# Own tiles for the signs of w3 and another VectorE order in the pairs of strips; a ring of eight slots in the first nine tiles of Wo

## The diff under test

Three things. (1) The sign of a w3 strip goes to one of two fp8 tiles of its own, in which VectorE then makes the ternary value in place; before, it shared the tile `sb` and the counters with the strips of w1 and w2, and there was one fp8 tile. Both ternaries of a pair's w3 strips are made in the next pair, right after sum_u2(m, 0); before, the first was made late in its own pair and the second there. (2) VectorE's order in a pair: the additions of the signs and s12, s34 move behind other work, s12 and s34 to the last third of the pair; ScalarE puts the sign of the first w3 strip between its two passes over the second strip. The tiles s1 and s2 are single ones now. (3) The ring of the 512 KB pieces has eight slots, not four, in the first nine tiles of Wo, with five pieces in each of these tiles and three in the later ones (four in each before). VectorE takes its pieces after norm2, none of them ahead of x1_tile, and ScalarE takes its pieces ahead of the copy of the third bank. Beside these the first three later x tiles are loaded after more casts of wv.

```diff
@@ class Pieces
-            gamma(("b", i), "ADAD")
+            gamma(("b", i), "ADADA" if i < 9 else "ADA")
...
-            sl = (n - lo + 4) % 8 if lo <= n <= hi else n % 4
+            if lo <= n <= hi:
+                sl = (n - lo + 4) % 8
+            elif lo2 <= n <= hi2:
+                sl = (8, 9, 10, 11, 0, 1, 2, 3)[(n - lo2) % 8]
+            else:
+                sl = n % 4
@@ tiles
+        ring += [f32(CS + 4096 * n, 1024) for n in range(4)]
...
-        wsum = [[b16(w + 2048 * k, 1024) for k in range(3)] for w in (WS0, WS1)]
+        s1_t, s2_t = b16(WS0, 1024), b16(WS0 + 2048, 1024)
+        s4_t = [b16(w + 4096, 1024) for w in (WS0, WS1)]
...
-        w3t = f8(W3T, 2048)
+        w3t = [f8(W3T, 2048), f8(WS1, 2048)]
@@ sync, load_strip: the slot of a strip of w3 is free
-                    sp.wait_ge(c_q, SC.signs[SC.rows[p]])
+                    sp.wait_ge(w_q, SC.rows[p][1] + 1)
@@ gpsimd
-                    pool.wait_ge(r_act, (2, 4, 6)[i - 1])
+                    pool.wait_ge(r_act, (5, 7, 8)[i - 1])
...
-                for k in Q3_AT.get(m - 1, [])[1:]:
-                    store_w3(k)
-                for k in Q3_AT.get(m, [])[:1]:
+                for k in Q3_AT.get(m - 1, []):
                     store_w3(k)
@@ scalar
+            def sign3(k):
+                n = SC.n[("w", k)]
+                act.wait_ge(s_ld[SC.slot[n]], 16 * SC.use[n])
...
+                after(act, w_st[k % 2], 16 * (k // 2))
+                act.activation(w3t[k % 2], cring[SC.slot[n]], AF.Sign, bias=thr[:, 4:5],
+                               saturate=False).then_inc(w_sgn, 1)
...
                 if i < NT:
+                    use_pieces(("b", i))
                     copy_o(i, 2)
-                    use_pieces(("b", i))
                     copy_o(i, 3)
...
                 if m + 1 < NPAIR:
-                    signs(("q", 2 * m + 3))
+                    signs(2 * m + 3, 0)
                 if w3:
-                    signs(("w", w3[0]))
+                    sign3(w3[0])
+                if m + 1 < NPAIR:
+                    signs(2 * m + 3, 1)
                 sigmoid(m, 1, 2)
                 sigmoid(m, 0, 0)
                 sigmoid(m, 1, 0)
                 if w3:
-                    signs(("w", w3[1]))
+                    sign3(w3[1])
@@ vector, tiles of Wo
-                if i < NT:
-                    use_pieces(("b", i), 0, 1)
-                else:
+                if i == NT:
                     threshold(1, 4, 2)
                 x1_tile(i - 1)
...
-                    use_pieces(("b", i), 1)
+                    use_pieces(("b", i))
                     stat_o(i, 2)
@@ vector, pairs
                 sum_u2(m, 0)
-                for k in Q3_AT.get(m - 1, [])[1:]:
-                    ternary(("w", k))
-                if m + 1 < NPAIR:
-                    add_signs(("q", 2 * m + 2))
+                for k in Q3_AT.get(m - 1, []):
+                    ternary(k)
                 sum_u2(m, 1)
-                if m + 1 < NPAIR:
-                    add_signs(("q", 2 * m + 3))
-                    s12(m + 1)
+                if more:
+                    add_signs(2 * m + 2)
                 sum_u3(m, 0)
                 out22(m, 0)
-                if m + 1 < NPAIR:
-                    s34(m + 1)
                 hidden(m, 1, 2)
                 hidden(m, 0, 0)
+                if more:
+                    add_signs(2 * m + 3)
                 out21(m, 0)
+                hidden(m, 1, 0)
                 abs_sum(m, 0, 1)
-                hidden(m, 1, 0)
                 sum_u3(m, 1)
                 out22(m, 1)
-                for k in Q3_AT.get(m, [])[:1]:
-                    ternary(("w", k))
+                if more:
+                    s12(m + 1)
                 hidden(m, 1, 3)
+                if more:
+                    s34(m + 1)
                 out12(m, 0)
```

More of the change, by code:

```diff
@@ L117, in __init__ @@
         hi = max(n for r in range(44) for n in self.at.get(("u", r), []))
-        self.last_wide = hi
-        seen, last = [0] * 8, [None] * 8
+        lo2 = min(n for i in range(9) for n in self.at[("b", i)])
+        hi2 = max(n for i in range(9) for n in self.at[("b", i)])
+        self.last_wide, self.last_wide2 = hi, hi2
+        seen, last = [0] * 12, [None] * 12
         self.slot, self.use, self.prev = [], [], []
         for n in range(len(self.rows)):
-            sl = (n - lo + 4) % 8 if lo <= n <= hi else n % 4
+            if lo <= n <= hi:
[4 more added lines that the diff above has]
+                sl = n % 4
             seen[sl] += 1
@@ L225, in __init__ @@
         for row in self.rows:
-            if row[0] in "qw":
+            if row[0] == "q":
                 c += 1
@@ L355, in build_nc @@
         cs_ld = sem("cossin_ld")
-        r_ld = [sem(f"ring_ld{n}") for n in range(8)]
+        r_ld = [sem(f"ring_ld{n}") for n in range(12)]
         r_act, r_dve = sem("ring_act"), sem("ring_dve")
@@ L381, in build_nc @@
         w_s1, w_s2, c_w = sem("w_s1"), sem("w_s2"), sem("c_w")
-        w_st = sem("w3_st")
+        w_sgn, w_q = sem("w_sgn"), sem("w_q")
+        w_st = [sem(f"w3_st{n}") for n in range(2)]
         w_ld = [sem(f"w3_ld{n}") for n in range(6)]
@@ L419, in load_piece @@
                 if p is None:
-                    if sl >= 4:
+                    if sl >= 8:
+                        sp.wait_ge(t_o, 64)
+                        sp.wait_ge(t_st, 60)
+                        sp.wait_ge(t_nd, 64)
+                        sp.wait_ge(a_fin, NU)
+                    elif sl >= 4:
                         sp.wait_ge(a_xn, NT)
@@ L459, in load_strip @@
                     else:
-                        sp.wait_ge(b_u, 8)
-                        sp.wait_ge(b_cp, 8)
+                        sp.wait_ge(r_act, PC.cnt[PC.last_wide2]["A"])
+                        sp.wait_ge(r_dve, PC.cnt[PC.last_wide2]["D"])
                 elif SC.rows[p][0] == "g":
@@ L491, in _ @@
             sp.wait_ge(h_st[1], 16 * 20)
-            sp.wait_ge(c_sgn, 2 * NHC + NHC)
+            sp.wait_ge(c_sgn, 2 * NHC)
+            sp.wait_ge(w_q, NHC)
             sp.wait_ge(c_g3[0], 44 - 18)
@@ L498, in load_w3 @@
                 sp.dma_start(out=w3q[:, lo:hi], in_=w3f[lo:hi].rearrange("h p o -> p h o")).then_inc(w_ld[n], 16)
-            sp.wait_ge(w_st, 16 * NHC)
+            sp.wait_ge(w_st[0], 16 * NHC // 2)
+            sp.wait_ge(w_st[1], 16 * NHC // 2)
             sp.wait_ge(c_u, done_u(NPAIR - 1, 5, 1))
@@ L549, in store_w3 @@
             def store_w3(k):
-                pool.wait_ge(c_q, SC.signs[("w", k)])
-                pool.dma_start(out=w3f[k], in_=w3t).then_inc(w_st, 16)
+                pool.wait_ge(w_q, k + 1)
+                pool.dma_start(out=w3f[k], in_=w3t[k % 2]).then_inc(w_st[k % 2], 16)
             for m in range(1, NPAIR + 1):
@@ L787, in weights @@
                 qa, qb = qop[m % 2]
-                s1, s2, s4 = wsum[m % 2]
-                return {1: qa[:, 0:1024], 2: qa[:, 1024:2048], 3: s4, 4: qb[:, 1024:2048], 5: s1, 6: s2,
+                return {1: qa[:, 0:1024], 2: qa[:, 1024:2048], 3: s4_t[m % 2], 4: qb[:, 1024:2048], 5: s1_t, 6: s2_t,
                         7: qb[:, 0:1024]}[prod]
@@ L990, in evict2, with signs @@
                              hv(bank16(((5, 6) if i < 15 else (3, 7))[half]))).then_inc(b_xnt, 1)
[L992 to L1000, removed]
+            def signs(k, part=None):
+                n = SC.n[("q", k)]
+                m = k // 2
+                w = m % 2
+                if part != 1:
+                    act.wait_ge(s_ld[SC.slot[n]], 16 * SC.use[n])
                     if k % 2 == 0 and m < 2:
@@ L1006, in signs @@
                         act.wait_ge(c_u, end_u(m - 2))
-                    dst = qop[m % 2][k % 2]
-                else:
[L1009 to L1016, removed]
+                    act.activation(qop[m % 2][k % 2], cring[SC.slot[n]], AF.Sign, bias=thr[:, 2 * w:2 * w + 1])
+                if part != 0:
+                    after(act, c_q, k)
+                    act.activation(sb, cring[SC.slot[n]], AF.Sign, bias=thr[:, 2 * w + 1:2 * w + 2]).then_inc(c_sgn, 1)
+            def sign3(k):
+                n = SC.n[("w", k)]
+                act.wait_ge(s_ld[SC.slot[n]], 16 * SC.use[n])
+                if k == 0:
+                    act.wait_ge(g_thr, 3)
+                after(act, w_st[k % 2], 16 * (k // 2))
+                act.activation(w3t[k % 2], cring[SC.slot[n]], AF.Sign, bias=thr[:, 4:5],
+                               saturate=False).then_inc(w_sgn, 1)
             for b in range(4):
@@ L1026, in _ @@
                 if i in (12, 14, 16):
-                    signs(("q", (i - 12) // 2))
+                    signs((i - 12) // 2)
                 if i < NT:
@@ L1074, in _ @@
             sigmoid0(0, 0)
-            signs(("q", 3))
+            signs(3)
             evict2(15)
@@ L1084, in _ @@
                 if m + 1 < NPAIR:
-                    signs(("q", 2 * m + 2))
```

(34 more changed lines are left out.)

## The program it belongs to

```python
x = x + _layernorm(attn(_layernorm(x), Wq, Wk, Wv, Wo))     # linear attention, 16 heads, 4 KV heads
x = x + _layernorm(ffn(_layernorm(x), w1, w2, w3))

def _quantize(w):                       # used by every product of the ffn
    gamma = jnp.mean(jnp.abs(w))
    return jnp.clip(jnp.round(w / (gamma + EPS)), -1.0, 1.0)
def _bitlinear(x, w):
    return jnp.matmul(x, _quantize(w).T)
x1 = _bitlinear(x, w1)                  # w1, w2: (5632, 2048)
x2 = _bitlinear(x, w2)
hidden = jax.nn.sigmoid(x1) * x2
return _bitlinear(hidden, w3)           # w3: (2048, 5632)
```

## Where the time went without the edit

| what | value |
|---|---|
| time, median of 3 (lowest to highest) | 2532.85 us (2530.87 to 2691.69) |
| the profiled execution: its time, its span on the slowest core | 2546.83 us, 2545.3 us |
| PE busy, VectorE (DVE) busy, ScalarE (ACT) busy, of the span | 94%, 56%, 46% |
| stage of Wo (485 to 775 us): PE busy, granted clock | 252.20 of 290 us, 0.95 |
| pairs without strips of w3 (806 to 1292 us): PE busy, clock | 481.59 of 486 us, 1.00 |
| pairs with strips of w3 (1292 to 1871 us): PE busy, clock | 535.44 of 579 us, 0.97 |
| a ScalarE pass over a strip (L1016), VectorE's addition (L1320), the ternary of a w3 strip (L1325) | 1998, 1225, 2346 ns |
| landing of a 1 MB strip after its issue: w1, w2, w3 | 6.0, 6.1, 6.5 us |

### Its profile

One profiled execution on the slowest core, in us unless ns is written; L12 is line 12 of the kernel. 1 busy time (PEld: TensorE's weight loads), 2 busy tenths in 40 slices (PEclk: granted clock), 3 DMA queues, 4 the chain that ended last, 5 costly groups with the idle time before them and its releaser, 6 DMA issues.

```text
span 2545.3 us, 34088 instructions; the slowest of 8 cores (2518.2 to 2545.3 us)
## 1 busy us (share of the span) xinstructions
PE 2396.9 (94%) x11414; PEld 1091.4 (43%) x11414; DVE 1436.3 (56%) x1982; ACT 1183.1 (46%) x1451; POOL 99.4 (4%) x159
## 2 busy tenths in 40 slices
PE   4999999988899999999998999998999999999998
PEld 2444444444344444444443444443444444444443
DVE  5578978666667676776666667766652111111111
ACT  4667877754465546455455555555540111011011
POOL 1000000000000000000000000000000000000000
PEclk9999999999899999999999999999999999999999
DMA  7897888687764556666556555556548221122220
GB/s 254 257 301 229 235 235 241 203 263 234 268 231 154 201 203 226 209 211 216 181 167 214 180 187 203 184 193 211 177 148 279 112 112 74 55 112 109 98 67 34
DMA packets 91386, 475.26 MB, mean 187 GB/s; under 512 B 9936, under 2 KB 10064, under 8 KB 57552
## 3 DMA queue, kind: packets, MB, share of 16 engines
q1 hardware_dynamic: 71968, 371.36, 44.0%
q0 software_dynamic: 19248, 101.72, 11.8%
HBM read 404.88 MB, written 68.16 MB: 186 GB/s over the span
## 4 chain that ended last, share of the span: by engine, by line
PE 58%; DVE 14%; DMA 12%; issue 8%; ACT 6%; DVEq 0%; SPq 0%; ACTq 0%; POOLq 0%; POOL 0%
PE psb L840 12%; PE psa L840 11%; PE psb L833 9%; PE psa L613 9%; PE psa L833 9%; DMA arena<-w2s 5%; DMA w3f<-arena 3%; DVE arena L1325 3%; ACT arena L1016 2%; PE psa L596 2%; DVE arena L1425 2%; DVE arena L1152 1%; DVE arena L1320 1%; DVE arena L1384 1%; DMA arena<-w3s 1%
## 5 line engine op out<-in xcount | busy, mean ns | idle before, releaser
L833 PE MATMUL psa<-arena 128*128 128x512 bf16 x2408 | 548.7, 383 | 45.2 <-DVE arena L1391 44.4
L833 PE MATMUL psb<-arena 128*128 128x512 bf16 x2408 | 550.8, 382 | 3.5 <-DVE arena L1391 3.5
L1152 DVE BATCH_NORM_STATS2 arena<-arena 128x6 f32<-128x512 f32 x256 | 163.7, 681 | 512.8 <-ACT arena L1109 478.2
L833 PEld LDWEIGHTS psa<-arena 128*128 128x128 bf16 x2408 | 234.7, 98 | 339.4 <-issue 65.0
L1016 ACT ACTIVATE arena<-arena 128x2048 bf16<-128x2048 f32 x132 | 263.7, 1998 | 250.1 <-DVE arena L1325 212.9
L833 PEld LDWEIGHTS psb<-arena 128*128 128x128 bf16 x2408 | 236.4, 99 | 299.7 <-issue 25.8
L840 PE MATMUL psa<-arena 128*128 128x512 fp8e4 x1408 | 307.4, 380 | 3.7 <-DMA arena<-w3f 3.6
L613 PE MATMUL psa<-arena 128*128 128x512 bf16 x1280 | 308.9, 379 | 0.6 <-DVE arena L1197 0.6
L840 PE MATMUL psb<-arena 128*128 128x512 fp8e4 x1408 | 305.2, 379 | 0.0
L1320 DVE TENSOR_TENSOR arena<-arena 128x2048 bf16<-128x2048 bf16 x86 | 105.4, 1225 | 199.2 <-ACT arena L1016 199.2
L840 PEld LDWEIGHTS psa<-arena 128*128 128x128 bf16 x1408 | 138.0, 98 | 171.8 <-issue 7.3
(11 more groups left out here) (134 smaller groups left out, 2272.9 us busy)
## 6 DMA issues: line engine op xcount, KB each, us to landing
arena<-w3s SPq DMA_DIRECT2D x88, 1024.0 KB, 6.5
arena<-w1s SPq DMA_DIRECT2D x88, 512.0 KB, 8.1
arena<-w2s SPq DMA_DIRECT2D x88, 512.0 KB, 7.4
arena<-w1s SPq DMA_DIRECT2D x44, 1024.0 KB, 6.0
arena<-w2s SPq DMA_DIRECT2D x44, 1024.0 KB, 6.1
arena<-x POOLq DMA_DIRECT2D x32, 1024.0 KB, 9.0
hids<-arena POOLq DMA_DIRECT2D x44, 512.0 KB, 4.6
arena<-wqk SPq DMA_DIRECT2D x40, 512.0 KB, 5.2
```

The lines of the kernel that those rows point to most:

```text
L833: mm = pe.matmul(bank(4 * j + BANKS[prod]), w[:, 128 * d:128 * d + 128], tokens(prod, j, d), start=(d == 0 and prod in (1, 4, 5, 6)), stop ...
L1152: return dve.bn_stats(st_[:, 6 * b:6 * b + 6], src[:, 512 * b:512 * b + 512]).then_inc(s, 1)
```

## Timing with the edit

Slower: a run takes 1.8% more time than it did.

The changed kernel takes 2578.2 us (median of 4 runs; 2532.39 us before on the same chip). The ratio is 1.0175 (95% interval 1.015 to 1.0199), so the change makes the kernel about 44 us slower.

The account below looks back on a forecast made before the run. The prediction took TensorE to bound the kernel, so that only its waits count. From 2533 us it took 25 us for Wo and added 20 us for the pairs with w3: 2528 us, no change, range 2490 to 2562 us.

Parts of the forecast that it names:

- What bounds the kernel: Whole kernel: TensorE bounds it, so only its waits count.
- The stage of Wo gains 25 us: Wo: PE's transposes no longer wait 22.2 us for norm2, and some cold matmuls go: 25 us less.
- A pair with w3 gets longer: Pairs with w3: late slots delay strips and passes; a pair takes about 28.0 us, 22 x 0.9 = 20 us more.
- The place of the wait: Pairs with w3: PE's wait moves from out22(m, 0) to the end of the pair.
- ScalarE's three passes: Pairs with w3: three passes of 2.0 us, with the w3 strip's wait between them, end at 19.7 us.
- The rivals: Pairs with w3, theories of the experiments: slots free too late, VectorE's new order and work, slower loads; no chances given.
- The pairs without w3: The earlier pairs: they keep a microsecond or two of slack; no term in the sum.
- The strongest way to slower: Pairs with w3: landings 7.5 us, PE cold after waits, 29.5 us a pair, +53 us; Wo gives 5; 2581 us; slower: 0.06.

## Looking back

### Why the prediction was wrong

The measured outcome is 44 us slower; the forecast was no change, 2528 us with a range up to 2562. The main cause of the outcome is that ScalarE makes the sign of a w3 strip between its two passes over the second strip of a pair, at a place where that w3 strip has not landed yet. The second strip of the pair was there 14.1 us into the pair (means of pairs 21 to 41 and eight cores; pair 20 has no ternaries of w3 to make yet), the sign of the w3 strip started at 18.1 us, and so the second pass ended at 22.0; VectorE's addition, then out22 and s34, on which PE waits, come behind it. With the two passes together again, and nothing else undone, the second strip was there at 14.1 us too, the second pass ended at 18.0, and the kernel took 2492.8 us and a pair with w3 25.2 us instead of 29.1: 22 x 3.9 = 86 us, and the two kernels differ by 85 us (2578.2 - 2492.8).

The end of the second pass sets the pair in every kernel that keeps VectorE's additions where the change put them: the pair ends 7.2 to 7.5 us after it.

| kernel | second pass ends, into the pair | a pair (21 to 41) takes |
|---|---|---|
| the two passes together | 18.0 us | 25.2 us |
| sign between the passes, w3 from data at rest in SBUF, not loaded | 18.0 us | 25.2 us |
| sign between the passes, first w3 ternary back in its own pair | 19.9 us | 27.2 us |
| the changed kernel | 22.0 us | 29.3 us |
| sign between the passes, w3 from data at rest, copies from HBM to HBM beside it | 23.9 us | 31.4 us |

1. *What bounds the kernel.* The prediction took TensorE's waits for the only ones that count. That held, but a wait cost more than its length. In the 22 pairs with w3 PE's waits grew from 38.5 to 77.3 us (mean of eight cores), and the matmuls from 549.0 to 562.8 us: after a wait of 4.34 us PE ran at a granted clock of 0.52, near the lower of its two levels, and at 1.00 before it. The prediction's sum for a pair had nothing for that; only its way to slower had.

2. *The stage of Wo gains 25 us.* Right in kind, too large: with this part alone the kernel gained 10 us, and in the changed kernel the mean core started its pairs 11.7 us sooner. The 22 us of wait were those of the slowest core; the mean of eight cores was 14.5, and it fell to 1.0. And the doubled ring brought a wait that the prediction didn't ask for: the first transposes of the stage waited 14.5 us instead of 5.7, because VectorE's first pieces go to the new slots, whose loads SyncE issues only after attention's last work. The gain of 13.5 us and this loss of 8.8 are waits alone; what else makes up the 11.7 us was not taken apart.

3. *A pair with w3 gets longer, since both ternaries now stand in the next pair and free two of three slots only there.* This is the step that failed, by its size. The mechanism was right, and so was the chain: slot, load, three passes, addition, out22, s12, s34. But the term was +20 us, and the stretch lost 52.6. Of the 33 us between, 9 are the starting point: 27.1 us a pair was read from two pairs of the slowest core, and the mean was 26.7 (22 x 0.4). The other 24 are the pair itself, 28.0 us forecast and 29.1 measured (22 x 1.1). Here two errors partly cancelled, which was luck: the second pass was put at 19.7 us and ended at 22.0, and from there to the end of the pair 8.3 us were allowed and 7.3 taken. The pass was late because the sign of the w3 strip started at 18.1 us (16.3 to 20.8), not at 15.7. The w3 strip had been given a landing of 6.3 us, which lies between two values of the table; as the second of three megabytes issued within 2.7 us it landed in 7.9 us (median; 5.8 in the kernel before). And the ternaries had been put 4.5 us into the pair; after a pair that makes the hidden values VectorE is still at that work, and they start at 5.5 us.

4. *The place of the wait.* It came where it was forecast, from out22's first half to the end of the pair. What the prediction didn't ask is which link of the chain could be taken out. It counted ScalarE's three passes as one block; the runs show that two of them don't need the third.

5. *The rivals.* VectorE's new order with s12 and s34 at the end is not the cause by itself: the same order and the same work ran at 25.2 us a pair, both with the passes together and with w3 read from data at rest. A late slot alone is none either: with the passes together the slots came free as late as in the changed kernel. And a free slot alone doesn't help: with w3 off the slots but copies from HBM to HBM beside it a pair took 31.0 us, because the sign of w3 also needs the fp8 store from its tile to have landed, which took 11.4 us there, and the second pass stood behind it. Late slots matter through the sign's place: with the first ternary back in its own pair, and the sign still between the passes, a pair took 27.1 us.

6. *How the delay reaches PE.* VectorE's additions for the second strip stand ahead of out21, sum_u3 and out22; it was idle 9.34 us before one while they stood behind. The Trainium skill's page "PSUM — Partial Sum Buffer", section "Engine vs sequencer instructions", says that the queues of ScalarE and VectorE are strictly first in, first out; the trace agrees, with those 9.34 us. With the addition moved behind out22 a pair took 27.3 us: that wait left, and the one for s34 took its place.

7. *The pairs without w3* were to keep a microsecond or two of slack, and the sum had nothing for them; they gained 4.5 us in 19 pairs.

8. *The strongest way to slower* was put at 2581 us by landings of 7.5 us and PE cold after each wait, 29.5 us a pair. Much of it came: 29.1 us a pair, landings of 6.2 us for the second strip and 7.9 for the w3 strip behind it, and the lower clock after a wait. It stood with a chance of 6 in 100 for slower by over 2%; the outcome, 1.75% slower, is within 2%, to which 82 in 100 were given, but outside the range.

The other parts of the change are gains that the order of ScalarE's passes hid: with that order undone the kernel was about 45 us faster than the kernel before (2492.8 against 2538.0 us on the same chip), 10 us of which come from Wo. Set against the kernel with the part of Wo alone (2529.5 us), the rest lies nearly all in the pairs with w3: 553.4 instead of 589.5 us, and 463.0 instead of 467.9 in the pairs without. How it divides between the own tiles for the signs, VectorE's order and the places of the ternaries was not tried apart.

### What to carry to other kernels

When an engine makes two passes that together feed the critical chain, put nothing between them that can wait for something that comes later than their own input: here one pass of 2.0 us in the middle cost 3.9 us in each of 22 pairs, since it brought its own wait for a load. It is the end of the last pass that counts, not how far the two stand apart. When a slot's last reader moves to a later place, follow the slot round the ring to the next reader of what is loaded there, and count the landing of a load that is issued right behind another. When a ring gets new slots, ask what has to end before their first load: here PE's first transposes of the stage waited 8.8 us longer. A change with several parts can hide a good one behind a bad one: the stretch table by stages shows it at once, and one part undone proves it.

### What the runs showed of the hardware

In the changed kernel three strips of 1 MB are issued within 2.7 us, the second strip of weights and then the two of w3; they landed in 6.2, 7.9 and 10.0 us (medians of eight cores, 1300 to 1850 us). In the kernel before, where the two strips of w3 were issued 2.1 us apart and the next strip 4 us behind them, they took 5.8 and 7.4 us. In one pair of the changed kernel the first two read like this:

```profile
arena<-w2s SPq DMA_DIRECT2D x1, 1024.0 KB, 7.8
...
arena<-w3s SPq DMA_DIRECT2D x1, 1024.0 KB, 9.0
```

With copies from HBM to HBM in SyncE's queue (2 MB a pair) the 256 KB fp8 stores that GpSimd issues landed in 11.4 us, against 7.1 us in the changed kernel and 5.4 us with neither the copies nor the loads of w3. The Trainium skill's page "DMA: Bandwidth & Descriptors", section "Issuing engines are not separate DMA queues", says that transfers issued by different engines run on the same 16 DMA engines and interleave; the 5.4, 7.1 and 11.4 us agree with that.

PE's granted clock fell to 0.52 after a wait of 4.34 us in the changed kernel, where eight matmuls of 128x512 took 3.43 us instead of 1.89. With the passes together, where PE's waits in 22 pairs sum to 16.4 us and not 77.3, it was 1.00 over that stretch, against 0.94 to 0.96 in the changed kernel.
